# Relative attention stacks: three stored terms, 18 loads of pieces, queries split and stored ahead of keys

**Trace summary.** The page is one execution under the profiler, slowest core; times in us unless marked ns, Lnnn a source line. Parts: engine busy times, 40 slices in busy tenths (PEclk is TensorE's granted clock), DMA queues, the critical chain, the costliest instruction groups (busy, mean ns, idle before and its releaser), DMA issues.

```text
span 4677.9 us, 143068 instructions
## 1 busy us (share of the span) xinstructions
PE 3614.5 (77%) x64161; PEld 2914.8 (62%) x64161; DVE 2543.1 (54%) x6070; ACT 1410.0 (30%) x2485; POOL 1298.8 (28%) x1400
## 2 busy tenths in 40 slices
PE   3777777777777777838898888888888888799950
PEld 2555555555555555627788877778778887676630
DVE  6555655655655554126566666666666666643322
ACT  1333333333333323302233332233233333233310
POOL 3323222333233213331222222222122222102247
PEclk9999999989999998969999999999999999899975
DMA  3343333333333323543322233333332223314433
GB/s 76 72 81 70 68 65 65 68 67 73 77 74 72 80 41 90 165 91 61 67 58 57 52 62 71 70 71 64 64 69 58 54 57 60 74 37 129 129 104 99
DMA packets 240643, 346.59 MB, mean 74 GB/s; under 512 B 51832, under 2 KB 201304, under 8 KB 232288
## 3 DMA queue, kind: packets, MB, share of 16 engines
q1 hardware_dynamic: 202464, 250.64, 26.3%
q0 software_dynamic: 31424, 85.75, 6.1%
q10 hardware_dynamic: 6144, 1.06, 0.1%
HBM read 185.35 MB, written 150.91 MB: 72 GB/s over the span
## 4 chain that ended last, share of the span: by engine, by line
PE 58%; DVE 17%; ACT 8%; issue 7%; DMA 4%; POOL 4%; SPq 1%; ACTq 1%; POOLq 0%; DVEq 0%
PE ps L1909 10%; PE ps L1905 9%; PE ps L1943 5%; DVE negmax L1183 5%; PE ps L1933 4%; PE ps L1846 3%; DVE negmax L1231 3%; ACT probs L934 3%; ACT probs L836 3%; POOL probs L778 3%; PE ps L1666 2%; PE ps L2036 2%; PE ps L2037 2%; PE ps L1648 2%; PE ps L1605 2%
## 5 line engine op out<-in xcount | busy, mean ns | idle before, releaser
L1409 DVE TENSOR_REDUCE mcol<-ps 128x256 f32<-128x1024 f32 x512 | 626.8, 1224 | 516.2 <-PE ps L1909 510.6
L934 ACT ACTIVATE probs<-ps 128x512 f32<-128x512 f32 x1024 | 555.8, 595 | 1099.6 <-PE ps L1933 1091.9
L1909 PE MATMUL ps<-q_stack,rel_stack 128*128 128x32 bf16 x16384 | 829.2, 193 | 54.4 <-issue 54.4
L1909 PEld LDWEIGHTS ps<-q_stack,rel_stack 128*128 128x128 bf16 x16384 | 629.0, 101 | 55.3 <-issue 55.3
L1183 DVE TENSOR_REDUCE negmax<-ps 128x1 f32<-128x384 f32 (+6 forms) x528 | 408.6, 799 | 167.7 <-PE ps L1607 164.3
L1905 PE MATMUL ps<-k_stack,probs 128*128 128x32 bf16 x8192 | 370.2, 178 | 103.5 <-DMA k_stack<-scr_rel_q 40.3
L1905 PEld LDWEIGHTS ps<-k_stack,probs 128*128 128x128 bf16 x8192 | 309.4, 97 | 165.2 <-issue 88.9
L1905 PE MATMUL ps<-k_stack,o_raw_win 128*128 128x32 bf16 x8192 | 369.5, 178 | 54.0 <-ACT probs L934 28.1
L836 ACT ACTIVATE probs<-ps 128x512 f32<-128x512 f32 (+2 forms) x512 | 339.0, 702 | 223.1 <-PE ps L1650 220.6
L1905 PEld LDWEIGHTS ps<-k_stack,o_raw_win 128*128 128x128 bf16 x8192 | 308.2, 97 | 116.4 <-ACT probs L934 70.4
L1933 PE MATMUL ps<-crow,sel_c 128*128 128x128 bf16 x4096 | 330.5, 226 | 53.0 <-DVE crow L1423 51.0
(11 more groups left out here) (307 smaller groups left out, 7052.8 us busy)
## 6 DMA issues: line engine op xcount, KB each, us to landing
yd<-probs SPq DMA_DIRECT2D x78, 256.0 KB, 2.2
scr_mla_q<-q_plain SPq DMA_DIRECT2D x96, 128.0 KB, 2.4
scr_mla_k<-k_parts SPq DMA_DIRECT2D x96, 128.0 KB, 2.4
q_stack<-scr_mla_q SPq DMA_DIRECT2D x16, 768.0 KB
k_stack<-scr_mla_k SPq DMA_DIRECT2D x16, 768.0 KB
scr_win_q<-q_plain SPq DMA_DIRECT2D x96, 128.0 KB, 2.4
scr_win_k<-k_parts SPq DMA_DIRECT2D x96, 128.0 KB, 2.4
q_stack<-scr_win_q SPq DMA_DIRECT2D x16, 768.0 KB
```

Source lines behind the costliest of these rows:

```text
L934: nc.scalar.activation(pr[:, 2 * n:2 * n + 2, :, l:l + LB], PS[:, b + n, :].rearrange("p (k h l) -> p k h l", k=2, h=H), ACT.Exp).then_inc ...
L1409: v.tensor_reduce(mcol[:, t % 2], src, AX.X, ALU.max).then_inc(s_rm, 1)
L1909: last = mm(out[:, :, 2 * u:2 * u + 2], rel_stack[:, c:c + P], qe[:, :, l0 + 2 * u:l0 + 2 * u + 2], start=False, stop=True, skip_group_che ...
```

**Timings so far.**

| what | value |
|---|---|
| median of 3 runs | 4666.42 us (4653.1 to 4667.39) |
| the profiled execution, its own time | 4679.76 us |
| its span | 4677.9 us |
| mean granted TensorE clock | 0.919 of full speed |
| PE, PE weight load, DVE, ACT, POOL busy | 77%, 62%, 54%, 30%, 28% |
| relative attention, first to last score matmul | 2091 to about 4163 us |

**Computes.**

```python
q = split_heads(lin(x, Wq, bq))          # 16 heads of 8
k = split_heads(lin(x, Wk, bk))
v = split_heads(lin(x, Wv, bv))
idx = r[None, :] - r[:, None] + (MAX_LEN - 1)
rel = rel_emb[idx]
qk = jnp.einsum('bhld,bhrd->bhlr', q, k) / np.sqrt(HEAD_DIM)
qk = qk + jnp.einsum('bhld,lrd->bhlr', q, rel)
att = jax.nn.softmax(qk, axis=-1)
out = jnp.einsum('bhlr,bhrd->bhld', att, v)
```

**Change tried.** In device memory each of the four scratch tensors holds the three terms once, not the six blocks. There are 12 stores for an element instead of 24. The six loads become 18: each stack is written in pieces of three, two and one block (384, 256, 128 KB for the whole queries, half that for the others); a query piece repeats one stored term, a key piece takes the first stored terms. The loads count alternately on two semaphores, and each waits for the load two before it. GpSimd splits the queries, with their even and odd copies, as soon as the queries are copied out, and only then the keys; SyncE stores the nine query tensors when they are ready, then the three of the keys. The total of bytes loaded is unchanged. A semaphore for a row of ones is replaced by an existing one.

The core of the diff; left out are the declarations of the semaphores, the old order of the split, where `s_parts` came after both, and the row of ones:

```diff
             return nc.dram_tensor(name, shape, dt, kind="Internal").ap()
 
-        scr = {(a, n): internal(f"scr_{a}_{n}", [6 * DH, H, T], BF16)
+        scr = {(a, n): internal(f"scr_{a}_{n}", [(3 if a == "rel" else 6) * DH, H, T], BF16)
                for a, names in (("win", ("q", "k")), ("mla", ("q", "k")), ("rel", ("qe", "qo", "q", "k")))
                for n in names}
...
@@ -354,8 +355,10 @@
             (bo0[:], row("L0_attn_bo")), (bo1[:], row("L1_attn_bo")),
         ] + col_loads
         NLOAD = 16 * len(loads)
-        SCR = {"win": 16 * 12, "mla": 16 * 12, "rel": 16 * 24}
-        STK = {"win": 16 * 3, "mla": 16 * 3, "rel": 16 * 6}
+        SCR = {"win": 16 * 12, "mla": 16 * 12, "rel": 16 * 9}
+        SCRK = 16 * 3
+        STK = {"win": 16 * 3, "mla": 16 * 3}
+        STKR = 16 * 9
...
@@ -422,27 +425,57 @@
                 for s in range(6):
                     p = Q_TERMS[s]
                     parts = [("q", q_plain[:, p, :]), ("k", k_parts[:, K_TERMS[s], :])]
-                    if a == "rel":
-                        parts += [("qe", q_parts[:, p * T:p * T + T]),
-                                  ("qo", q_parts[:, 3 * T + p * T:3 * T + p * T + T])]
                     for n, src in parts:
                         dst = scr[a, n][DH * s:DH * s + DH].rearrange("d h t -> h d t")
                         sp.dma_start(dst, src).then_inc(s_scr[a], 16)
 
             def load_stacks(e, a, par):
                 sp.wait_ge(s_scr[a], e * SCR[a] + SCR[a])
-                if a == "rel":
-                    for n, name in enumerate(("qe", "qo")):
-                        sp.dma_start(q_stack[par][64 * n:64 * n + 6 * DH], scr[a, name]).then_inc(s_stk[a], 16)
-                        heads = slice(n * HT, n * HT + HT)
-                        sp.dma_start(k_pair[par][64 * n:64 * n + 6 * DH], scr[a, "k"][:, heads]).then_inc(s_stk[a], 16)
-                        sp.dma_start(q_pair[par][64 * n:64 * n + 6 * DH, heads], scr[a, "q"][:, heads])\
-                          .then_inc(s_stk[a], 16)
-                else:
-                    sp.dma_start(q_stack[par][SHIFT:SHIFT + 2].rearrange("p h t -> p (h t)"), zrow_d)\
-                      .then_inc(s_stk[a], 16)
-                    sp.dma_start(q_stack[par][0:6 * DH], scr[a, "q"]).then_inc(s_stk[a], 16)
-                    sp.dma_start(k_stack[par][0:6 * DH], scr[a, "k"]).then_inc(s_stk[a], 16)
+                sp.dma_start(q_stack[par][SHIFT:SHIFT + 2].rearrange("p h t -> p (h t)"), zrow_d)\
+                  .then_inc(s_stk[a], 16)
+                sp.dma_start(q_stack[par][0:6 * DH], scr[a, "q"]).then_inc(s_stk[a], 16)
+                sp.dma_start(k_stack[par][0:6 * DH], scr[a, "k"]).then_inc(s_stk[a], 16)
+
+            def store_rel_parts(e):
+                sp.wait_ge(s_parts["rel"], e * 2 + 1)
+                for p in range(3):
+                    for n, src in (("qe", q_parts[:, p * T:p * T + T]),
+                                   ("qo", q_parts[:, 3 * T + p * T:3 * T + p * T + T]), ("q", q_plain[:, p, :])):
+                        sp.dma_start(scr["rel", n][DH * p:DH * p + DH].rearrange("d h t -> h d t"), src)\
+                          .then_inc(s_scr["rel"], 16)
+                sp.wait_ge(s_parts["rel"], e * 2 + 2)
+                for p in range(3):
+                    sp.dma_start(scr["rel", "k"][DH * p:DH * p + DH].rearrange("d h t -> h d t"), k_parts[:, p, :])\
+                      .then_inc(s_scrk, 16)
+
+            def load_rel_stacks(e, par):
+
+                loads = []
+                for n, name in enumerate(("qe", "qo")):
+                    loads.append((q_stack[par][64 * n:64 * n + 6 * DH], scr["rel", name], False))
+                for n in range(2):
+                    heads = slice(n * HT, n * HT + HT)
+                    loads.append((q_pair[par][64 * n:64 * n + 6 * DH, heads], scr["rel", "q"][:, heads], False))
+                for n in range(2):
+                    heads = slice(n * HT, n * HT + HT)
+                    loads.append((k_pair[par][64 * n:64 * n + 6 * DH], scr["rel", "k"][:, heads], True))
+                begun = 0
+                sp.wait_ge(s_scr["rel"], e * SCR["rel"] + SCR["rel"])
+                for stack, src, keys in loads:
+                    if keys and begun == 12:
+                        sp.wait_ge(s_scrk, e * SCRK + SCRK)
+                    for first, count in ((0, 3), (3, 2), (5, 1)):
+                        dst = stack[DH * first:DH * first + DH * count].rearrange("p h t -> p (h t)")
+                        if keys:
+                            piece = src[0:DH * count].rearrange("d h t -> d (h t)")
+                        else:
+                            piece = src[DH * (3 - count):DH * (3 - count) + DH].rearrange("(r d) h t -> r d (h t)", r=1)\
+                                .to_broadcast([count, DH, src.shape[1] * T])
+
+                        if begun >= 2:
+                            sp.wait_ge(s_stkr[begun % 2], e * STKR + 16 * (begun // 2))
+                        sp.dma_start(dst, piece).then_inc(s_stkr[begun % 2], 16)
+                        begun += 1
 
...
@@ -612,10 +645,36 @@
             assert made[0] == NCONST, made[0]
 
             def split_parts(e, a):
-                links = {"mla": e * 4, "win": e * 4 + 2, "rel": e * 3 + 4 * B}[a]
+                links = {"mla": e * 4, "win": e * 4 + 2, "rel": e * 5 + 4 * B}[a]
                 prev = job_before(a, e)
                 if prev is not None:
                     pool.wait_ge(s_scr[prev[0]], prev[1] * SCR[prev[0]])
+                if a == "rel":
+
+                    pool.wait_ge(s_qkf[a], e * 2 + 1)
+                    g.tensor_tensor(q_plain[:, 0], q_f[:], one[:].to_broadcast([P, T]), ALU.mult).then_inc(s_linkp, 1)
+                    pool.wait_ge(s_linkp, links + 1)
+                    g.tensor_tensor(q_plain[:, 1], q_f[:], q_plain[:, 0], ALU.subtract)
+                    g.tensor_tensor(q_f[:], q_f[:], q_plain[:, 0], ALU.subtract).then_inc(s_linkp, 1)
+                    pool.wait_ge(s_linkp, links + 2)
+                    g.tensor_tensor(q_plain[:, 2], q_f[:], q_plain[:, 1], ALU.subtract).then_inc(s_linkp, 1)
+                    pool.wait_ge(s_linkp, links + 3)
+                    halves = q_parts[:].rearrange("p (n x) -> p n x", n=2)
+                    for p in range(3):
+                        last = g.tensor_tensor(halves[:, :, p * T:p * T + T - 1:2],
+                                               q_plain[:, p].rearrange("p (u n) -> p n u", n=2),
+                                               one[:].to_broadcast([P, T]).rearrange("p (n u) -> p n u", n=2), ALU.mult)
+                    last.then_inc(s_parts[a], 1)
+                    pool.wait_ge(s_qkf[a], e * 2 + 2)
+                    if prev[0] == "rel":
+                        pool.wait_ge(s_scrk, e * SCRK)
+                    g.tensor_tensor(k_parts[:, 0], k_f[:], one[:].to_broadcast([P, T]), ALU.mult).then_inc(s_linkp, 1)
+                    pool.wait_ge(s_linkp, links + 4)
+                    g.tensor_tensor(k_parts[:, 1], k_f[:], k_parts[:, 0], ALU.subtract)
+                    g.tensor_tensor(k_f[:], k_f[:], k_parts[:, 0], ALU.subtract).then_inc(s_linkp, 1)
+                    pool.wait_ge(s_linkp, links + 5)
+                    g.tensor_tensor(k_parts[:, 2], k_f[:], k_parts[:, 1], ALU.subtract).then_inc(s_parts[a], 1)
+                    return
                 pool.wait_ge(s_qkf[a], e * 2 + 2)
                 g.tensor_tensor(q_plain[:, 0], q_f[:], one[:].to_broadcast([P, T]), ALU.mult)
                 g.tensor_tensor(k_parts[:, 0], k_f[:], one[:].to_broadcast([P, T]), ALU.mult).then_inc(s_linkp, 1)
...
@@ -1946,7 +1994,8 @@
                     last.then_inc(s_pv["rel"], 1)
 
                 pe.wait_ge(s_v["rel"], i + 1)
-                pe.wait_ge(s_stk["rel"], i * STK["rel"] + STK["rel"])
+                for n in range(2):
+                    pe.wait_ge(s_stkr[n], i * STKR + STKR)
 
                 for t in range(NS):
                     scores(t, 0)
```

More of the change, by code:

```diff
@@ L257, in two_layers @@
         s_scr = {a: sem("parts_stored_" + a) for a in ATT}
-        s_stk = {a: sem("stacks_loaded_" + a) for a in ATT}
+        s_stk = {a: sem("stacks_loaded_" + a) for a in ("win", "mla")}
+        s_stkr = [sem(f"rel_stack_pieces_loaded_{n}") for n in range(2)]
         s_sc = {a: sem("scores_for_max_" + a) for a in ("win", "mla")}
@@ L306, in two_layers @@
         s_hu = sem("block_gated_1")
-        s_hone = sem("row_of_ones_set")
         s_dn = sem("block_down")
@@ L310, in two_layers @@
         s_ys = [sem(f"block_out_stored_{n}") for n in range(NBUF)]
+        s_scrk = sem("rel_key_parts_stored")
         s_kz = sem("rel_stacks_cleared")
@@ L516, in prep @@
             def prep(e, par):
-                store_parts(e, "rel")
-                load_stacks(e, "rel", par)
+                store_rel_parts(e)
+                load_rel_stacks(e, par)
                 store_meta(e, 1)
@@ L627, in split_parts @@
```

(6 more changed lines are left out.)

**Outcome.** The edit hardly moved the run time (-0.4%).

The changed kernel took 4650.65 us (median of 20 runs, 4637.67 to 4658.4), the kernel before 4668.0 us (20 runs, 4653.1 to 4681.27): a ratio of 0.996, with a 95% interval of 0.9951 to 0.9969. That is a gain of 0.4%, where 3.4% was forecast.

What follows compares the result with a forecast made beforehand. TensorE was taken to set the pace in the second layer. Four fifths of 180 us of stalls (150 us) plus 8 us at element 0 gave 4666 - 158 = about 4508 us, range 4450 to 4600 us.

Steps and rivals of the forecast that it cites:

- the stalls cost about 12 us at each of 15 elements: Second layer, after each element's stack loads are issued: TensorE loses 12.9 us at one element; 15 at 12 us, 180 us at most.
- the paced loads take 30 to 40 us and still end before the next element: Stack loads of each element, at most two pieces under way: 30 to 40 us instead of some 21, before the next element.
- element 0 gains 8 us: First element of the second layer: earlier start and slower paced loads nearly cancel, some 8 us gained.
- the stalls vanish because fewer bytes are under way: Stack loads: instruction fetches wait behind a fifth of the data or less, not 3 MB, so TensorE should mostly not starve.
- The strongest way to a slower end: Stack loads: 18 latency-bound pieces, 54 us; some 10 us wait 15 times, stalls stay: about 4800 us; chance of slower 0.04.

**Why the prediction was right about the stalls and wrong about the time.**

The forecast was 4508 us, from 4450 to 4600; 4650.65 us were measured.

**The cause of the outcome.** The change removes nearly all of TensorE's issue stalls in the relative attention, in which it waits for its next instructions (166.8 us before, 1.8 after), and puts almost as much idle time in their place: at each of the last 15 elements TensorE waits some 10.5 us for its stacks, 157.9 us in all. The stacks come late because 18 pieces, held to two under way, need 53.9 us. With that limit alone taken away, all else as in the changed kernel, the waits are 0.5 us, the stalls 0.3 us, and the time is 0.9614 of the kernel before (4482.45 us beside 4657.52). The limit thus costs 0.996 - 0.9614 = 3.5% of 4660 us, about 160 us. The traces say the same: an element takes 127.6 us with it and 116.9 us without, times 15.

**That the stalls cost about 12 us at each of 15 elements** (159 us of issue waits and the low clock behind them) was right in size. An element took 129.9 us in the kernel before and 116.9 us in the changed kernel without its limit, which has no stalls: 13.0 us less, which also counts whatever else the change saves.

**That the paced loads take 30 to 40 us and still end before the next element** is the step that failed. It took 53.9 us. The estimate was a guess around the six unpaced loads, which it put at 21 us (they took some 24), and no row had the rate of a load that repeats a stored term. Twelve query pieces of 2.3 MB took 42.5 us, with 18% of the DMA engines busy where only they ran, and the key pieces waited behind them although most engines were idle. In the kernel without the limit they ran beside them, and the stacks landed after 42 us. So the slow shape alone uses up the forecast's 30 to 40 us and nearly all of the 43 us until TensorE is free for the next element: it then began its elements 0.2 to 2.3 us after the last load. The limit adds the 12 us that there was no room for.

**That element 0 gains 8 us** failed for the same reason in the main. Its loads began 20 us sooner (2047.3 against 2066.8 us), but its first score matmul came at 2101.6 us instead of 2090.8: 11 us lost. TensorE's wait for these stacks grew from 40.3 to 55.2 us; without the limit it is 44.3 us, so 4 us of the growth are not the limit's.

**That the stalls vanish because fewer bytes are under way** was half right. In the kernel before, the same limit on its six loads brought the issue waits from 166.8 to 92.7 us, so the depth of the queue counts. But in the changed kernel the shape is enough to remove them: a load that repeats a term up to three times occupies at most about three of 16 engines, and with all 18 pieces issued without a wait no stall came back. When the same pieces were made of loads of eight rows, which keep about eight engines busy, 102.5 us of stalls returned without the limit and 22.2 with it. With the repeating shape the limit, which the forecast credited, only brought the cost; with either of the two other shapes it does take stalls away.

**The strongest way to a slower end** had 18 paced loads at 6 us a piece, bound by latency, 54 us in all, and a wait of 10 us at each element. The numbers came true: 53.9 us for 18 pieces, two at a time, are 6.0 us a piece. The reason did not: with all pieces issued at once, where no round trip holds up the next, the stacks still took 42 us, so their rate binds them for the most part. Its other half, that the stalls also stay, did not come either, so the two cancelled instead of adding up to 4800 us.

**What is left over.** Idle time for stalls and stacks comes out 7.8 us worse than before (172.8 new, 165.0 gone), yet the traced span is 28.5 us shorter (the medians differ by 17.4 us). TensorE's busy time fell from 3614.5 to 3581.7 us for the same 64161 matmuls. One still stand per element instead of two lowers the clock less often, which fits; that this is all of it was only argued.

**What to carry to other kernels.**

When a limit on loads under way replaces a burst, work out from a measured rate how long the chain of pieces now is, and compare it with the time until the data is needed. Here the slack was 43 us and the chain 54; without the limit it was 42, which is just enough. Look at the DMA share during the loads: where it was about 0.2, the pieces left room for other traffic by their shape, and a limit on top only added time; where it was about 0.5, with loads of eight rows, the limit still paid (0.9758 of the kernel before with it, 0.9851 without). And a stall of an engine "for nothing" while its loads keep the DMA engines busy is a sign that its instructions are waiting in line: leave engines free, or shorten the queue. Here loads that repeat a term, at a DMA share of about a quarter, took away all of it, and at most two loads under way 74 of 166.8 us. Half the engines free was not enough: with eight-row loads and no limit, at a DMA share of 0.5, 102.5 us of stalls stayed.

**What the runs showed of the hardware that was not expected.**

TensorE's instructions come over the same DMA engines as the data. One issue stall of the kernel before began at 2453.0 us and lasted 8.1 us. Here are its DMA queues from 2453.1 to 2460.9 us (packets, MB, share of 16 engines):

```profile
q1 hardware_dynamic: 137, 1.20, 101.5%
q8 instruction: 1, 0.02, 1.4%
```

The loads fill all 16 engines, and one packet of the instruction queue q8 gets through. It landed 1.4 us before TensorE went on. The same holds for all 30 issue stalls of that kernel, 166.8 us together: each ends 1.3 to 1.9 us after such a packet has landed, whereas at the 15 waits for stacks in the changed kernel the last such packet had landed 9 to 15 us before. In that kernel q8 has 506 packets with 8.29 MB, 16.4 KB each. (The Trainium skill, "Runtime: NRT & Kernel Launch", section "Instruction fetch mechanics", says that the instruction memory is refilled in blocks of 16 KiB, 256 instructions, and that crossing a block is mostly hidden. The size agrees, and 506 blocks of 256 are 129,536 instructions, close to TensorE's 128,322 matmuls and weight loads. Hidden it was not: 166.8 us of issue waits, until the engines were left free.)

Which of the 16 engines carries an instruction packet is not in the traces. So it stays open why some eight busy engines still stall TensorE and three do not.

The rate of a load did not follow the number of engines it used: loads of eight rows moved 68 GB/s with 8.3 engines busy and 2.0 us for a packet of 16 KB, loads that repeat a term 70 GB/s with 2.9 engines and 0.61 us for a packet. The six loads of 48 rows of the kernel before, issued together, moved 118 to 157 GB/s at a DMA share of 0.87 to 1.02 (stretches of 5 us from 2310 to 2330 us). What limits a load to few rows was not isolated and stays open.
